# Relative cross-attention on one core: the key projection moved from the batch end into the middle of the batch, with two key buffers and reversed halves in one slot

## The chip, the cores and the metric

One core of a Trainium2 chip. The metric is the device time of one execution in microseconds (us), and the median over several executions is compared. Engines are named as in the profile: PE is TensorE (PEld its weight loads), DVE is VectorE, ACT is ScalarE, POOL is GpSimd, SP is SyncE, which issues the DMAs.

## The reference, cut to what matters

The kernel is a decoder of two layers on 16 sequences of 112 tokens, width 256, with a context of 375 rows for each sequence. It runs as six stages. The change touches one, the cross-attention of the second layer with relative positions (16 heads of 16 channels):

```python
q = (x @ Wq + bq).reshape(b, t, NUM_HEADS, HEAD_DIM)
k = (y @ Wk + bk).reshape(b, kv_t, NUM_HEADS, HEAD_DIM)
v = (y @ Wv + bv).reshape(b, kv_t, NUM_HEADS, HEAD_DIM)
content = jnp.einsum('bthd,bThd->bhtT', q + r_w_bias, k)
pe = (_sinusoid_reversed(b, kv_t, DMODEL) @ Wp + bp).reshape(b, kv_t, NUM_HEADS, HEAD_DIM)
rel = _relative_shift(jnp.einsum('bthd,bThd->bhtT', q + r_r_bias, pe))
attn = (content + rel) * (1.0 / math.sqrt(HEAD_DIM))
attn = attn * mask - 10000000000.0 * (1.0 - mask)
p = jax.nn.softmax(attn, axis=-1)
out = jnp.einsum('bhtT,bThd->bthd', p, v).reshape(b, t, DMODEL) @ Wo + bo
```

The layer norm behind it follows in the same stage. Everything is float32.

## The kernel before, in words

The stage is `relative_attention`, lines 1258 to 1730. Each engine has its own program, written out by hand, and all of them walk through the same loop: `n` from -2 to 17, and in it four **slots**, `g` from 0 to 3, of four heads each. Semaphores join the engines. At step `n` three batches (a batch is one sequence) are in work at once: the scores of batch `n`, the relative scores of batch `n + 1`, and the probabilities and values of batch `n - 1`; behind them come the output projection and norm of `n - 2`.

In a slot PE does, in this order (lines 1536 to 1562): `content(n, g)`, the products of the queries with the keys `kt` (line 1436); `turn_probs` for two chunks, transposes of finished probabilities (1489); `relative(n + 1, g)`, the products with the positions (1453); the third chunk of `turn_probs`; some small work of single slots; `values(n - 1, g)` (1503). Content and relative use the same four PSUM banks, 0 to 3, one bank for each of the four heads. Each goes in two **halves**: half 0 is banks 0 and 1, half 1 banks 2 and 3. So in a slot:

- DVE adds the loaded relative scores to the content of each half (`add`, line 1673), which frees the half's banks. Each half counts up the semaphore `add`.
- The relative matmuls of a half wait for this, and then ACT copies half 0 (line 1610, semaphore `ra`) and DVE half 1 (line 1702, semaphore `rv`) to `rel_out`, which SP stores to DRAM (1349). The shift of the relative scores comes about in storing rows of 376 and loading rows of 375; SP loads them two slots ahead of their use (1343).
- The content of the next slot waits for these copies.
- POOL multiplies the four heads' scores with the mask (1404); a slot later DVE adds the mask's offset and takes the maxima, one instruction for each head (1681); after that ACT takes the exponentials (1582), which PE transposes.

Behind slot 3 comes the **batch end**. PE runs `keys(n + 1)`, eight matmuls into banks 0 and 1 (line 1462), and then `context_values(n)`, twelve matmuls into banks 2 and 3 (1473), both from the context columns `ct`, which SP loads a batch ahead into one of two buffers (1358). ACT brings the keys to `kt` with their bias, two instructions (1640), and counts `k_sb`. DVE makes the two variants of the next queries (1662), waits for the value projection and adds its bias (`f_vm`, 1729). Then slot 0 of the next batch begins: half 0 of its content waits for `kt`, half 1 for DVE's `f_vm`, because this frees banks 2 and 3. There is one `kt`, of 128 x 2 x 375.

PE, ACT, DVE and POOL each run their own instructions in the order in which they are written. The order is nowhere planned by a program.

Of the kernel before, what the change touches and what calls it, by code (L numbers as in the profile page):

```python
# [8 lines left out]
ACT = mybir.ActivationFunctionType  # L9
AX_X = mybir.AxisListType.X  # L10

B, S, D = 16, 112, 256
T = B * S
C = 375
CP = 125
CC = C // CP
DK = D // 128
# [883 lines left out]
def relation_attention(nc, ps, a, x2, ys, slot, gate0, x4):  # L901
# [21 lines left out]
    with Scope(nc) as m:  # L923
# [58 lines left out]
        stored = [m.sem(f"d_stored{u}") for u in range(U)]  # L982
        WEIGHTS = 14 * 16

        with nc.Block() as block:
            @block.sync
            def _(sp):
# [13 lines left out]
                def hold(sem, count):  # L1001

                    sp.wait_ge(s["weights"], WEIGHTS)
                    sp.wait_ge(sem, count)
# [34 lines left out]
            def _(pe):  # L1039
                pe.wait_ge(s["weights"], WEIGHTS)  # L1040
                pe.wait_ge(s["ident"], 1)
# [100 lines left out]
            def _(dve):  # L1142
                dve.wait_ge(s["weights"], WEIGHTS)
                dve.wait_ge(s["ones"], 1)
# [113 lines left out]
def relative_attention(nc, ps, a, x4, rel_d, x5, held, loaded):  # L1258

    Q = H // 4  # L1260
    SCALE = float(HD) ** -0.5
    T_BANKS, MASK_BANK, PV_BANK = (4, 5), 6, 7
    WEIGHTS = 13 * 16
    c_cols = a["ctx_T"].rearrange("(k p) (b c) -> p k b c", p=128, b=B)
    nth = turned_order()
    with Scope(nc) as m:
# [8 lines left out]
        bk = m.sb("f_bk", [128, DK])  # L1275
# [16 lines left out]
        qc = m.sb("f_qc", [128, 2, DK, 2, S])  # L1292
        rel_out = m.sb("f_rel_out", [S, 2, 4, CW])
        rel_in = m.sb("f_rel_in", [S, Q, 4, C])
        ct = m.sb("f_ct", [128, 2, DK, C])
        kt = m.sb("f_kt", [128, DK, C])
        vm = m.sb("f_vm", [CP, CC, 2, D])
        mask = m.sb("f_mask", [S, 2, C])
        sc = m.sb("f_sc", [S, H, C])
# [10 lines left out]
        s = m.sems("f", "weights ident0 ident hm pm vzero rzero mhalf pre pos pos_sb xq qr qc k k_sb v_p v content0 content1 rel0 rel1 ra rv add mul moff nmax prob"  # L1310
                   " turned drained pv rinv rx att xb o h2 ln_stats ln_aggr ln_vare ln_rstd x5")
# [7 lines left out]
        def live(b):  # L1319

            return 0 <= b < B

        def rel_heads(b, g):

            return rel_d[b, 8 * (g // 2) + g % 2:8 * (g // 2) + 8:2]

        with nc.Block() as block:
# [60 lines left out]
            def _(pool):  # L1388
# [5 lines left out]
                pool.wait_ge(s["mhalf"], 1)  # L1394
                pool.wait_ge(s["weights"], WEIGHTS)

# [18 lines left out]
            def _(pe):  # L1415

                def content(b, g):

                    j, e, i = g // 2, g % 2, b * Q + g
                    if g == 0:  # L1420
                        pe.wait_ge(s["k_sb"], b + 1)
                        pe.wait_ge(s["qc"], b + 1)
                    for half in range(2):
                        if g:
                            if live(b + 1):
                                pe.wait_ge(s[("ra", "rv")[half]], i + Q)
                            else:
                                pe.wait_ge(s["add"], 2 * i - 1 + half)
                        elif half:
                            if b:  # L1430
                                pe.wait_ge(s["v"], b)
                            else:
                                pe.wait_ge(s["rv"], Q)
                        for r in (2 * half, 2 * half + 1):
                            rows = slice(32 * r, 32 * r + 32)
                            mm = nc.tensor.matmul(ps[0:S, r, 0:C], qc[rows, b % 2, j, e, :], kt[rows, j, :], start=True, stop=True)  # L1436
                        mm.then_inc(s[f"content{half}"], 1)

                def relative(b, g):

                    j, e, i = g // 2, g % 2, b * Q + g
                    if g == 0:
                        pe.wait_ge(s["qr"], b + 1)
                    for half in range(2):
                        if b:
                            pe.wait_ge(s["add"], 2 * (i - Q) + half + 1)
                        elif g:
                            pe.wait_ge(s[("ra", "rv")[half]], i)
                        else:
                            pe.wait_ge(s["pos_sb"], 1)  # L1450
                        for r in (2 * half, 2 * half + 1):
                            rows = slice(32 * r, 32 * r + 32)
                            mm = nc.tensor.matmul(ps[0:S, r, 0:C], qr[rows, b % 2, j, e, :], pe_t[rows, j, :], start=True, stop=True)  # L1453
                        mm.then_inc(s[f"rel{half}"], 1)

                def keys(b):

                    pe.wait_ge(got_ct[b % 2], 16 * (b // 2 + 1))
                    pe.wait_ge(s["ra"], b * Q + Q)
                    for j in range(DK):  # L1460
                        for k in range(DK):
                            mm = nc.tensor.matmul(ps[:, j, 0:C], wk[:, k, j * 128:(j + 1) * 128], ct[:, b % 2, k, :], start=k == 0, stop=k == DK - 1)
                    mm.then_inc(s["k"], 1)
# [65 lines left out]

                pe.wait_ge(s["weights"], WEIGHTS)  # L1530
                for j in range(DK):
                    for k in range(DK):
                        mm = nc.tensor.matmul(ps[:, 2 * j, 0:C], wp[:, k, j * 128:(j + 1) * 128], sin[:, k, :], start=k == 0, stop=k == DK - 1)
                mm.then_inc(s["pos"], 1)
                pe.wait_ge(s["ident"], 1)
                for n in range(-2, B + 2):
                    for g in range(Q):
                        tb, tg = (n - 1, g + 1) if g < Q - 1 else (n, 0)
                        if live(n):
                            content(n, g)  # L1540
                        if live(tb):
                            turn_probs(tb, tg, (0, 1))
                        if live(n + 1):
                            relative(n + 1, g)
                        if live(tb):
                            turn_probs(tb, tg, (2,))
                        if g == 0 and live(n - 2):
                            project_out(n - 2)
                        if g == 2 and live(n + 2):
                            pe.wait_ge(s["xq"], 16 * (n + 3))  # L1550
                            turn_rows(("xt", n + 2), xq)
                        if g == Q - 1:
                            if live(n - 2):
                                pe.wait_ge(s["x5"], n - 1)
                                turn_rows(("x5", n - 2), x[:, n % 2, :])
                            if live(n + 2):
                                project_queries(n + 2)
                            if live(n - 1):
                                pe.wait_ge(s["rx"], n)
                                turn_rows(("r", n - 1), rx)  # L1560
                        if live(n - 1):
                            values(n - 1, g)
                    if live(n + 1):
                        keys(n + 1)
                    if live(n):
                        context_values(n)

            @block.scalar
            def _(act):
# [18 lines left out]
                for j in range(DK):  # L1588
                    op = nc.scalar.activation(pe_t[:, j, :], ps[:, 2 * j, 0:C], ACT.Identity, bias=bp[:, j:j + 1])
                op.then_inc(s["pos_sb"], 1)  # L1590
                for n in range(-2, B + 2):
                    for g in range(Q):
# [4 lines left out]
                        if live(tb):  # L1597
                            i = tb * Q + tg
# [4 lines left out]
                        if live(n + 1):  # L1603
                            i = (n + 1) * Q + g
# [12 lines left out]
                        if g == Q - 1:  # L1617
                            if live(n - 2):
                                drained(held["xt"][:, :, (n - 2) * S:(n - 1) * S], ("x5", n - 2), 128, DK * S)
                            if live(n + 2):  # L1620
# [4 lines left out]
                                for j in range(DK):  # L1625
                                    op = nc.scalar.activation(q[:, j, :], ps[:, T_BANKS[nth["q", n + 2] % 2], j * S:(j + 1) * S], ACT.Identity, bias=bqs[:, j:j + 1], scale=SCALE)
# [5 lines left out]
                        if g == 0 and live(n):  # L1632
# [1 line left out]
                            if n:  # L1634
                                act.wait_ge(s["nmax"], n * Q)
                            nc.scalar.activation(ps[0:S, MASK_BANK, 0:C], mask[:, n % 2, :], ACT.Copy, bias=-1.0e10, scale=1.0e10).then_inc(s["moff"], 1)
                    if live(n + 1):
                        act.wait_ge(s["k"], n + 2)
                        for j in range(DK):
                            op = nc.scalar.activation(kt[:, j, :], ps[:, j, 0:C], ACT.Identity, bias=bk[:, j:j + 1])  # L1640
                        op.then_inc(s["k_sb"], 1)

            @block.vector
            def _(dve):
# [21 lines left out]
                def add(b, g):  # L1666

                    i = b * Q + g
                    dve.wait_ge(got_rel[g], 16 * (b + 1))
                    for half in range(2):  # L1670
                        dve.wait_ge(s[f"content{half}"], i + 1)
                        part = slice(4 * g + 2 * half, 4 * g + 2 * half + 2)
                        nc.vector.tensor_tensor(sc[:, part, :], ps[0:S, 2 * half:2 * half + 2, 0:C], rel_in[:, g, 2 * half:2 * half + 2, :], ALU.add).then_inc(s["add"], 1)  # L1673
# [11 lines left out]
                for n in range(-2, B + 2):  # L1685
                    for g in range(Q):
# [6 lines left out]
                        if live(n):  # L1693
                            add(n, g)
                        if live(n + 1):
                            i = (n + 1) * Q + g
# [26 lines left out]
                    if live(n):  # L1723
# [4 lines left out]
                        for e in range(2):  # L1728
                            op = nc.vector.tensor_tensor(vo[:, :, e, :, e, :], vp[:, :, :, e, :], vb[:, :, e, :].unsqueeze(1).broadcast_to([CP, CC, HG, HD]), ALU.add)  # L1729
# [577 lines left out]
```

## Time and profile before

| | us |
|---|---|
| median of 3 runs | 2096.74 |
| lowest, highest run | 2093.44, 2097.85 |
| the profiled execution's own time | 2092.51 |
| its span, first to last instruction | 2090.8 |
| busy in the span: PE, DVE, ACT, POOL | 1637.3, 990.8, 763.7, 416.5 |
| the relative attention's stretch, about | 990 to 1560 |
| busy in it: PE, DVE, ACT, POOL | 496.28, 372.26, 336.73, 224.19 |
| granted TensorE clock, mean of the span and of that stretch | 0.841, 0.88 |

The profile comes from one execution. Durations of matmuls are modelled at their ends. The granted clock is a share of full speed: 1.00 is 2.4 GHz, 0.50 is 1.2 GHz; the value of a stretch is the mean of the two. In a row of the timeline, the brackets tell how long the engine was idle ahead of it and what ended that.

### The profile page before, as it was taken

The page shows a single profiled execution, that of the slowest core. Times are in us where ns is not written, and L with a number is a line of the kernel's source. Part 1 is how long each engine was busy: PE and PEld are TensorE (multiplying, and loading weights), DVE is VectorE, ACT ScalarE, POOL GpSimd, SP SyncE. Part 2 cuts the span into 40 slices and gives each one's busy share as a digit, 9 for nine tenths or more (in the row PEclk, how much of TensorE's full clock was granted, in tenths as well). Part 3 has the DMA queues.
Part 4 walks back from the last instruction along what each step waited for, and adds up shares of the span by engine and source line. Part 5 has one row for each costly group of instructions (what it writes and reads, how often), then busy time and mean ns, then how long its engine had stood idle before and what let it go on. Part 6 is the DMA issues. An engine that isn't in the chain of part 4 may idle for free. (4 is left out here: it accounts for less than half of the span.)

```text
span 2090.8 us, 28373 instructions
## 1 busy us (share of the span) xinstructions
PE 1637.3 (78%) x9448; PEld 1171.6 (56%) x9448; DVE 990.8 (47%) x2734; ACT 763.7 (37%) x2281; POOL 416.5 (20%) x381
## 2 busy tenths in 40 slices
PE   5438744889457777674889888888879999999997
PEld 3327634777345555553455555555556667777664
DVE  5624440111178888883476766666741312111142
ACT  3213310111046565563365656665652111111110
POOL 0001322000300000000243434343433320001500
PEclk7658767999767776675699998989978999999998
DMA  2134436676400000001776666666647002551100
GB/s 59 44 104 128 123 104 222 225 263 214 137 5 14 9 9 9 9 9 44 209 206 175 194 179 195 184 182 182 194 152 200 24 33 75 159 157 45 47 18 18
DMA packets 188873, 238.09 MB, mean 114 GB/s; under 512 B 30130, under 2 KB 176050, under 8 KB 188268
## 3 DMA queue, kind: packets, MB, share of 16 engines
q1 hardware_dynamic: 179820, 226.56, 35.9%
q0 software_dynamic: 8960, 10.35, 1.8%
q8 instruction: 51, 0.84, 0.2%
q14 instruction: 42, 0.34, 0.1%
HBM read 170.02 MB, written 69.82 MB: 115 GB/s over the span
## 5 line engine op out<-in xcount | busy, mean ns | idle before, releaser
L1404 POOL TENSOR_TENSOR f_sc<-f_sc,f_mask 112x1500 f32<-112x1500 f32 x64 | 198.9, 3107 | 325.4 <-DVE f_sc L1673 325.4
L1582 ACT ACTIVATE f_sc<-f_sc,f_nmax 112x375 f32<-112x375 f32 x256 | 154.0, 603 | 43.9 <-DVE f_nmax L1681 43.9
L1489 PEld LDWEIGHTS ps<-f_ident,f_sc 112*125 112x125 f32 x768 | 104.2, 207 | 89.5 <-issue 73.3
L2168 DVE TENSOR_TENSOR g_h<-ps,g_sil 128x448 f32<-128x448 f32 x64 | 40.0, 625 | 205.4 <-ACT g_sil L2041 205.4
L1453 PE MATMUL ps<-f_pe,f_qr 32*112 32x375 f32 x512 | 107.4, 602 | 37.6 <-DVE f_sc L1673 33.4
L1489 PE MATMUL ps<-f_ident,f_sc 112*125 112x112 f32 x768 | 127.9, 307 | 9.5 <-ACT f_pt L1575 7.0
L1111 ACT ACTIVATE d_sc<-d_sc,d_nmax 112x112 f32<-112x112 f32 x256 | 95.3, 373 | 107.0 <-DVE d_nmax L1238 107.0
L2041 ACT ACTIVATE g_sil<-ps 128x448 f32<-128x448 f32 x64 | 34.8, 544 | 248.6 <-PE ps L1936 248.6
L1673 DVE TENSOR_TENSOR f_sc<-ps,f_rel_in 112x750 f32<-112x750 f32 x128 | 114.0, 930 | 19.1 <-PE ps L1436 18.8
L1681 DVE CUSTOM_DVE_ANT_0 f_sc<-f_sc,ps 112x375 f32<-112x375 f32 x256 | 122.8, 536 | 0.0
L1575 ACT ACTIVATE f_pt<-ps 125x448 f32<-125x448 f32 x192 | 96.4, 534 | 69.4 <-PE ps L1489 69.2
L1936 PE MATMUL ps<-xt,sg 128*128 128x448 f32 x256 | 108.5, 547 | 0.9 <-ACT g_yd L2057 0.6
L1132 ACT ACTIVATE d_rel<-d_rp,d_coef 112x112 f32<-112x112 f32 x256 | 96.8, 466 | 32.6 <-DVE d_rp L1205 32.6
L1936 PE MATMUL ps<-xt,su 128*128 128x448 f32 x256 | 107.4, 542 | 0.0
L1950 PE MATMUL ps<-sd,g_h 128*128 128x256 f32 x448 | 101.6, 379 | 0.0
L1702 DVE COPY f_rel_out<-ps 112x750 f32<-112x750 f32 x64 | 60.1, 940 | 79.1 <-PE ps L1453 77.1
L1950 PEld LDWEIGHTS ps<-sd,g_h 128*128 128x128 f32 x448 | 85.1, 190 | 21.2 <-issue 11.0
L766 PE MATMUL ps<-c_xt,c_w 128*128 128x128 f32 x672 | 90.4, 299 | 6.6 <-ACT c_xt L795 6.6
L93 POOL TENSOR_TENSOR d_agg<-d_agg,d_mhalf 112x1 f32<-112x1 f32 x32 | 17.6, 549 | 388.1 <-DVE d_agg L68 388.1
L766 PEld LDWEIGHTS ps<-c_xt,c_w 128*128 128x128 f32 x672 | 86.4, 212 | 12.4 <-ACT c_xt L795 10.1
L1436 PE MATMUL ps<-f_kt,f_qc 32*112 32x375 f32 x512 | 85.2, 616 | 5.6 <-DVE f_vm L1729 4.5
L862 DVE TENSOR_SCALAR c_ht<-ps,c_b 128x128 f32<-128x128 f32 x84 | 23.7, 345 | 132.3 <-PE ps L766 132.3
(362 smaller groups left out, 3239.4 us busy)
## 6 DMA issues: line engine op xcount, KB each, us to landing
c_w<-in_L_ffn_W SPq DMA_DIRECT2D x42, 1024.0 KB
rel<-f_rel_out SPq DMA_DIRECT2D x64, 658.0 KB, 4.3
f_rel_in<-rel SPq DMA_DIRECT2D x64, 656.2 KB, 6.1
g_rg<-in_L_ffn_rg SPq DMA_DIRECT2D x8, 1024.0 KB, 11.5
g_ru<-in_L_ffn_ru SPq DMA_DIRECT2D x8, 1024.0 KB, 12.6
g_rd<-in_L_ffn_rd SPq DMA_DIRECT2D x8, 1024.0 KB, 10.8
b_ct<-in_ctx_T SPq DMA_DIRECT2D x16, 375.0 KB
b_cr<-in_ctx SPq DMA_DIRECT2D x16, 375.0 KB
```

The costliest lines, as they stand in the source:

```text
L766: mm = nc.tensor.matmul(ps[:, bank, col:col + MT], w1[:, u, k, f * 128:(f + 1) * 128], xt[:, u, k, :], start=k == 0, stop=k == DK - 1)
L1111: op = nc.scalar.activation(sc[:, 1 - p, h, :], sc[:, 1 - p, h, :], ACT.Exp, bias=nmax[:, 1 - p, h:h + 1], accum_out=rsum[:, 1 - p, h:h + 1])
L1132: op = nc.scalar.activation(rel0[:, p, h, :], rp[:, p, 0, :], ACT.Identity, bias=coef[:, p, h, 2:3], scale=coef[:, p, h, 0:1])
L1404: nc.gpsimd.tensor_tensor(part, part, mask[:, n % 2, :].unsqueeze(1).broadcast_to([S, 4, C]), ALU.mult).then_inc(s["mul"], 1)
L1453: mm = nc.tensor.matmul(ps[0:S, r, 0:C], qr[rows, b % 2, j, e, :], pe_t[rows, j, :], start=True, stop=True)
L1489: mm = nc.tensor.transpose(ps[0:CP, t, r * S:(r + 1) * S], sc[:, 4 * g + r, c * CP:(c + 1) * CP], ident[:, :])
L1575: nc.scalar.activation(out, src.rearrange("p (k s) -> p k s", s=S), ACT.Copy).then_inc(s["drained"], 1)
L1582: op = nc.scalar.activation(sc[:, h, :], sc[:, h, :], ACT.Exp, bias=nmax[:, h:h + 1], scale=-1.0, accum_out=rsum[:, b % 2, head:head + 1])
L1673: nc.vector.tensor_tensor(sc[:, part, :], ps[0:S, 2 * half:2 * half + 2, 0:C], rel_in[:, g, 2 * half:2 * half + 2, :], ALU.add).then_inc(s ...
L1681: op = nc.vector.tensor_tensor_reduce(sc[:, h, :], sc[:, h, :], ps[0:S, MASK_BANK, 0:C], scale=-1.0, scalar=3.0e38, op0=ALU.add, op1=ALU.m ...
L1936: mm = nc.tensor.matmul(ps[:, u % 2 + bank, 0:HALF], wt[:, k, f * 128:(f + 1) * 128], xt[:, k, cols], start=k == 0, stop=k == DK - 1)
L1950: mm = nc.tensor.matmul(ps[:, 4 + i // 2, i % 2 * D:(i % 2 + 1) * D], h[:, f % 2, i * 128:(i + 1) * 128], sd[:, f, :], start=f == 0 and i ...
```

## The change

The keys of batch `n + 1` are projected at the end of slot 1 of step `n` (`KEYS_AT` is 2: the content of slot 2 comes next on PE), not at the batch end. ACT evicts them at the end of its slot 1. As slots 2 and 3 of batch `n` still read the keys of `n`, `kt` becomes two buffers. Banks 0 and 1 hold the new keys when slot 2 begins; so the content of slot 2 takes half 1 first, and half 0 waits for `k_sb`. The additions and relative matmuls of slot 2 take the same order, and the waits are counted to match. The projection now waits for `ra` of slot 1 and no more for that of slot 3.

```diff
+    KEYS_AT = 2
...
-        kt = m.sb("f_kt", [128, DK, C])
+        kt = m.sb("f_kt", [128, 2, DK, C])
...
+        def halves(g):
+
+            return (1, 0) if g == KEYS_AT else (0, 1)
...
-                    for half in range(2):
-                        if g:
+                    for half in halves(g):
+                        if g == KEYS_AT and half == 0 and live(b + 1):
+                            pe.wait_ge(s["k_sb"], b + 2)
+                        elif g:
                             if live(b + 1):
                                 pe.wait_ge(s[("ra", "rv")[half]], i + Q)
                             else:
-                                pe.wait_ge(s["add"], 2 * i - 1 + half)
-                        elif half:
+                                pe.wait_ge(s["add"], 2 * i - 1 + halves(g - 1).index(half))
+                        elif not half:
+                            pe.wait_ge(s["ra"], b * Q + Q)
+                        else:
...
-                            mm = nc.tensor.matmul(ps[0:S, r, 0:C], qc[rows, b % 2, j, e, :], kt[rows, j, :], start=True, stop=True)
+                            mm = nc.tensor.matmul(ps[0:S, r, 0:C], qc[rows, b % 2, j, e, :], kt[rows, b % 2, j, :], start=True, stop=True)
...
-                    for half in range(2):
+                    for order, half in enumerate(halves(g)):
                         if b:
-                            pe.wait_ge(s["add"], 2 * (i - Q) + half + 1)
+                            pe.wait_ge(s["add"], 2 * (i - Q) + order + 1)
+                        elif g == KEYS_AT and half == 0:
+                            pe.wait_ge(s["k_sb"], 1)
...
-                    pe.wait_ge(s["ra"], b * Q + Q)
+                    pe.wait_ge(s["ra"], b * Q + KEYS_AT)
...
-                    if live(n + 1):
-                        keys(n + 1)
+                        if g == KEYS_AT - 1 and live(n + 1):
+                            keys(n + 1)
...
-                    if live(n + 1):
-                        act.wait_ge(s["k"], n + 2)
-                        for j in range(DK):
-                            op = nc.scalar.activation(kt[:, j, :], ps[:, j, 0:C], ACT.Identity, bias=bk[:, j:j + 1])
-                        op.then_inc(s["k_sb"], 1)
+                        if g == KEYS_AT - 1 and live(n + 1):
+                            act.wait_ge(s["k"], n + 2)
+                            for j in range(DK):
+                                op = nc.scalar.activation(kt[:, (n + 1) % 2, j, :], ps[:, j, 0:C], ACT.Identity, bias=bk[:, j:j + 1])
+                            op.then_inc(s["k_sb"], 1)
...
-                    for half in range(2):
+                    for half in halves(g):
                         dve.wait_ge(s[f"content{half}"], i + 1)
```

## Rows read from the trace of the kernel before

**Rows 1.** Stretches: 13 batches, one of them; us, busy by engine, PEclk, DMA share, GB/s.

```profile
1069.89:1513.06 443.17, 392.26 (x3188) 240.14 (x3188) 305.96 (x742) 272.74 (x726) 182.55 (x91) 0.91 0.65 185
1173.73:1206.26 32.53, 29.41 (x251) 18.02 (x247) 23.48 (x58) 20.67 (x58) 14.05 (x7) 0.95 0.68 195
```

**Rows 2.** Waits from 1080 to 1480: us in total, times, longest.

```profile
DVE f_rel_out L1702 <- PE ps L1453: 57.4, 48, 1.8
...
DVE f_vm L1729 <- PE ps L1473: 44.4, 11, 4.0
```

**Rows 3.** Timeline, slots 1 and 2 of the batch from 1173.73; start, us, engine, line.

```profile
1187.69 1.78 DVE L1673 TENSOR_TENSOR f_sc<-ps,f_rel_in 112x750 f32<-112x750 f32 x2
...
1194.60 1.77 DVE L1673 TENSOR_TENSOR f_sc<-ps,f_rel_in 112x750 f32<-112x750 f32 x2
1194.71 0.61 ACT L1582 ACTIVATE f_sc<-f_sc,f_nmax 112x375 f32<-112x375 f32 x1 [1.99 <-DVE f_nmax L1681]
...
1196.42 0.27 PEld L1453 LDWEIGHTS ps<-f_pe,f_qr 32*112 32x112 f32 x4 [0.57 <-DVE f_sc L1673]
...
1197.43 0.94 DVE L1702 COPY f_rel_out<-ps 112x750 f32<-112x750 f32 x1 [1.06 <-PE ps L1453]
...
1198.76 0.90 PE L1436 MATMUL ps<-f_kt,f_qc 32*112 32x375 f32 x8
...
1200.25 1.78 DVE L1673 TENSOR_TENSOR f_sc<-ps,f_rel_in 112x750 f32<-112x750 f32 x2
```

**Rows 4.** Timeline of the batch end from 1206 to 1215.

```profile
1206.26 2.79 PE L1462 MATMUL ps<-f_ct,f_wk 128*128 128x375 f32 x8
...
1208.88 2.75 PE L1473 MATMUL ps<-f_wv,f_ct 128*125 128x256 f32 x12
1209.08 1.04 ACT L1640 ACTIVATE f_kt<-ps,f_bk 128x375 f32<-128x375 f32 x2 [2.19 <-PE ps L1462]
...
1211.67 0.39 SPq L1358 DMA_DIRECT2D f_ct<-in_ctx_T  x1
1211.67 1.02 DVE L1729 TENSOR_TENSOR f_vm<-ps,f_bv 125x384 f32<-125x384 f32 x2 [4.04 <-PE ps L1473]
...
1212.75 0.89 PE L1436 MATMUL ps<-f_kt,f_qc 32*112 32x375 f32 x4 [0.30 <-DVE f_vm L1729]
...
1213.57 1.12 PE L1489 MATMUL ps<-f_ident,f_sc 112*125 112x112 f32 x8
...
1214.62 1.00 PE L1453 MATMUL ps<-f_pe,f_qr 32*112 32x375 f32 x8
```

**Rows 5.** Timeline, slots 1 and 2 of the following batch.

```profile
1220.21 1.78 DVE L1673 TENSOR_TENSOR f_sc<-ps,f_rel_in 112x750 f32<-112x750 f32 x2
...
1224.19 0.90 PE L1436 MATMUL ps<-f_kt,f_qc 32*112 32x375 f32 x8
...
1228.08 2.44 PE L1453 MATMUL ps<-f_pe,f_qr 32*112 32x375 f32 x8 [1.67 <-DVE f_sc L1673]
...
1230.64 0.94 DVE L1702 COPY f_rel_out<-ps 112x750 f32<-112x750 f32 x1 [1.76 <-PE ps L1453]
...
1234.92 1.78 DVE L1673 TENSOR_TENSOR f_sc<-ps,f_rel_in 112x750 f32<-112x750 f32 x2 [1.38 <-PE ps L1436]
```

**Rows 6.** Two stretches, columns as in rows 1.

```profile
1191.28:1194.69 3.41, 3.41 (x33) 2.01 (x26) 3.41 (x11) 1.44 (x5) 2.12 (x2) 0.50 0.74 207
1228.90:1235.70 6.80, 6.80 (x49) 4.01 (x47) 3.68 (x11) 4.40 (x13) 3.44 (x2) 0.50 0.62 168
```

**Rows 7.** Timeline at the stage's first batch, where DVE waits for content.

```profile
1017.22 0.90 PE L1436 MATMUL ps<-f_kt,f_qc 32*112 32x375 f32 x8 [1.13 <-ACT f_kt L1640]
1018.23 1.79 DVE L1673 TENSOR_TENSOR f_sc<-ps,f_rel_in 112x750 f32<-112x750 f32 x2 [2.82 <-PE ps L1436]
```

**Rows 8.** One line's instructions: duration ns, least, median and most.

```profile
L1462 PE MATMUL ps<-f_ct,f_wk x128: 476/478/860, 1013.0 to 1515.4; 128*128 128x375 f32 x128
```

**Rows 9.** DMA issues of the stage: count, KB each, median us to landing.

```profile
f_rel_in<-rel SPq DMA_DIRECT2D x64, 656.2 KB, 6.1
f_ct<-in_ctx_T SPq DMA_DIRECT2D x15, 375.0 KB
```

## The prediction

> **What bounds the kernel now.** The change touches one stage, the relative attention, so I read that stage alone, in four views. First the stretches: 13 batches in a row, batch end to batch end, take 443.17 us, 34.09 each, in which TensorE is busy for 30.17 us, VectorE for 23.54 and ScalarE for 20.98, at a granted clock of 0.91; one batch among them takes 32.53 us at 0.95 [rows 1]. No engine is full, so a loop of waits sets the time. Second the waits: VectorE waits again and again for two things, the second pair of relative matmuls ahead of its copy (48 times), and the value projection ahead of the bias addition (11 times, 4.0 us each) [rows 2]. It hardly waits for anything else. So the path of a batch is what VectorE does in each slot (two additions, copy, four maxima), with TensorE's answers in between, and at the batch end a wait of 4 us.
>
> Third the timeline of the undisturbed batch, slot by slot. Slot 1 takes 6.91 us from addition to addition (1187.69 to 1194.60), slot 2 takes 5.65 (to 1200.25); VectorE stands still only for the 1.06 us that the relative matmuls need [rows 3]. At the batch end TensorE runs the key projection first (1206.26) and the value projection 2.62 us behind it (1208.88). VectorE has nothing left from 1207.63 on and waits 4.04 us, until 1211.67 [rows 4]. The keys of the next batch stand ahead of what VectorE waits for.
>
> Fourth the clock. In the next batch TensorE pauses 1.67 us in slot 2, waiting for the additions; then the clock is at half (1.2 GHz) from 1228.9 to 1235.7. The relative matmuls take longer, VectorE waits 1.76 us instead of 1.06 for them and 1.38 us more for the content matmuls, and slots 1 and 2 together take 14.71 us (1220.21 to 1234.92) instead of 12.56 [rows 3, 5, 6]. Three batches in four look like this. In the fourth the half clock lies earlier, around the end of slot 1, for 3.4 us (1191.28 to 1194.69), and costs VectorE nothing [rows 6]. 13 x (34.09 - 32.53) = 20.3 us is what the half clock takes in these batches [rows 1].
>
> **The change, part by part.** *Batch end.* The eight key matmuls and the two ScalarE evictions leave it. The value projection moves up by 2.62 us. VectorE is free 1.42 us before the moved-up end (1211.67 - 2.62 = 1209.05 against 1207.63), so the whole 2.62 us is gained; the remaining wait is still for the value projection, and the second half of the content matmuls still follows the bias addition (1212.75) as now [rows 4]. ScalarE no longer holds its exponentials behind the wait for the keys there; they fed nothing that was late.
>
> *Slot 2, the price.* Let a be the start of slot 1's additions. TensorE reaches the end of slot 1 at a + 3.98 (1220.21 to 1224.19) [rows 5]; call that K, the new place of the keys. Their wait for the first half of the relative copy is over by then, so they start at K.
> - Keys done for ScalarE at K + 2.82 (1206.26 to 1209.08), the copies 1.04 us more: K + 3.86 [rows 4]. ScalarE's next work is the exponentials of slot 2, ahead of which it now stands idle for 1.99 us, until a + 7.02; they start at a + 7.84, 0.8 us later, and their readers come in slot 3 [rows 3].
> - Reversed halves: the half in banks 2 and 3 goes straight behind the keys at K + 2.62 (where the value projection follows them now), and its addition starts 1.01 us later (1017.22 to 1018.23) [rows 4, 7]: a + 7.61, where now it is a + 6.91.
> - The other half waits for the copies, K + 3.91; its addition starts at a + 8.90 and ends 0.89 us later, a + 9.79.
> - Behind this wait stand in TensorE's queue the transposes and the relative matmuls. Transposes 0.82 us behind a half, the relative matmuls 1.05 behind these (1212.75, 1213.57, 1214.62) [rows 4], VectorE's copy 1.01 behind the half that it reads (1196.42 to 1197.43) [rows 3]: K + 3.91 + 0.82 + 1.05 + 1.01 = K + 6.79 = a + 10.77.
> - From copy to the next additions 2.82 us (1197.43 to 1200.25) [rows 3]: a + 13.59 instead of a + 12.56. TensorE's content matmuls of slot 3 come 2.34 us behind the later relative half (1196.42 to 1198.76), at about a + 12.2, and have 1.01 us to their addition: in time, by 0.4 us.
>
> So slot 2 loses 1.03 us and the batch gains 2.62 - 1.03 = 1.59 us at full clock. The loss could be nothing, if the copies hide wholly behind the first half's addition, or 2 us, if TensorE and not VectorE ends slot 2.
>
> *The clock.* The pause of 1.67 us in front of which the clock falls in three batches of four is the very place where 2.8 us of key matmuls go. I take it that those falls are gone. The fall of the fourth kind comes before K, and nothing ahead of it changes: I keep it for 3 batches of 13. It would then slow the first half of the keys; at half clock one takes 860 ns for 478, 1.8 times [rows 8], which over some 2 us of them makes about 1.5 us.
>
> The Trainium skill says under TensorE: Matmul & The Clock Gate, "A second HAM failure mode: psum-queue depth-cycling", that short pauses between groups of matmuls, while PSUM banks are cycled, are enough to make the clock swing between its two levels. The fall behind a pause of 1.67 us agrees. By that rule the short pauses that stay, in slots 0 and 1, could bring it down again; that is the first rival.
>
> *At no cost.* The second key buffer only takes space: its writer would otherwise overwrite keys that slots 2 and 3 still read. The waits with new counts are over when reached. No DMA moves. The next context columns are issued when the value projection is done (1211.67) [rows 4], so they too come 2.6 us earlier, and are now wanted at K, 12.5 us after the issue instead of a batch later; the stage's score loads of 656 KB land in 6.1 us and these are 375 KB [rows 9]. If that cover were gone, TensorE would stand in slot 1 with all its queue. GpSimd's mask product of slot 2 starts about 1 us later; its reader is in slot 3. The scores that SP stores in slot 2 wait for both halves of the copy, 1 us later, and are loaded a batch later.
>
> *Sum.* 13 x 1.59 = 20.7; clock 20.3, less 3 x 1.5 = 4.5 for the falls that stay; the batch before these 13 gains 1.6; the first two, at half clock and without a full pipeline, I set at nothing (within 3 us either way). Together 38.1 us. The profiled execution took 2092.51 us for a span of 2090.8: 2054.4. The median of the runs, 2096.74, lies 4.2 us higher; against it 2058.6, and I give 2059.
>
> **The rivals.** *The clock keeps falling as often, at another of TensorE's pauses* (the waits for the additions in slots 0 and 1), at the same price. For it: these pauses stay. Against it: in the batches shown the clock never falls in slot 0 today. Only 20.7 + 1.6 = 22.3 us come: 2074.
>
> *The clock falls in front of the keys in every batch*, for 6.8 us. The keys then need 5.08 us instead of 2.82 and start 0.3 late: next additions at a + 16.2, 3.6 us worse than undisturbed, less 2.62: a batch of 33.5 us, 0.55 better than the mean now; with the ends some 9 us: 2088. For it: the short fall is at this place already.
>
> *Slower: the half clock lasts from the keys to the copy of slot 2.* The same fall, but TensorE's parts of the chain (2.82 + 0.82 + 1.05 + 1.01 = 5.70) all run 1.8 times as long: copy at a + 15.3, additions at a + 18.15, 5.6 worse than undisturbed, less 2.62: 35.5 us a batch, 1.4 over the mean now, 13 x 1.4 = 18: 2115. It decides from a stretch of half clock of about 11 us; the stretches of today are 6.8 and 3.4 [rows 6], which speaks against it.
>
> *No difference*: the slot loses what the end gains, as when the columns came late or TensorE bounded slot 2 by over 2 us. Nothing in the rows shows it.
>
> **How the numbers follow.** Forecast 0.60 (2059), falls elsewhere 0.18 (2074), keys always at half clock 0.09 (2088), slower 0.08 (2115), no difference 0.05. The forecast's own bounds: slot 2 at no loss gives 13 more, no short falls 4.5 more, so 2041; slot 2 at 2 us takes 13 back, 2072. The range, 2040 to 2092, takes in the two middle rivals and leaves out the slower one and most of no difference. What a measurement can tell from no change is 0.2%, 4 us: faster 0.87, same 0.05, slower 0.08.
>
> **What would show it.** Right: batches of about 31 us; VectorE's wait for the value projection near 1.4 us; the keys right behind slot 1; in slot 2 the halves' additions apart by some 0.4 us; a granted clock above 0.95 over the batches. Wrong: half clock over the keys in most batches, a wait of TensorE for the columns ahead of the keys, VectorE waiting for content matmuls in slot 3, or a batch end that is not shorter.

## The result and the profile after

The changed kernel takes 2062.02 us (median of 4 runs, 2060.74 to 2070.54) against 2095.51 of the kernel before (4 runs). The ratio is 0.9849, interval 0.982 to 0.9877: 1.5% faster, and the range forecast held it (2059 was forecast).

The stretches first, as in [rows 1]: a batch that the clock does not disturb, one that it does, and 13 batches in a row, taken here from one bias addition of the values (`f_vm`) to another; the same 13 take 443.28 us in the kernel before, counted in this way. Columns: us, busy by engine, PEclk, DMA share, GB/s.

```profile
1109.26:1140.29 31.03, 28.05 (x248) 17.10 (x250) 23.63 (x58) 20.76 (x56) 14.05 (x7) 1.00 0.72 204
...
1394.92:1429.17 34.25, 31.27 (x248) 18.86 (x250) 23.38 (x58) 20.87 (x56) 14.04 (x7) 0.90 0.65 184
1078.23:1490.37 412.14, 373.12 (x3190) 226.94 (x3192) 305.20 (x738) 269.52 (x725) 182.74 (x91) 0.98 0.70 199
```

The undisturbed batch goes from 32.52 to 31.03 us, the clock of the 13 from 0.91 to 0.98, and the 13 together lose 31.1 us; the span loses 31.8. The waits from 1080 to 1440 answer to [rows 2]: VectorE's wait for the value projection falls from 44.4 us to 17.6 in 11 waits. The wait for the content matmuls, 12.1 us in 9 waits before (in disturbed batches), is 18.2 us in 22 waits now.

```profile
DVE f_rel_out L1713 <- PE ps L1464: 47.8, 45, 1.4
...
DVE f_sc L1684 <- PE ps L1445: 18.2, 22, 4.0
DVE f_vm L1740 <- PE ps L1484: 17.6, 11, 2.4
```

Slots 1 and 2 of an undisturbed batch, in order of time (against [rows 3, 5]). The lines have moved by 5 to 11: the additions are L1684 now, the keys L1473, their copies L1651, the content L1445, the copy to `rel_out` L1713.

```profile
1148.83 1.78 DVE L1684 TENSOR_TENSOR f_sc<-ps,f_rel_in 112x750 f32<-112x750 f32 x2
...
1152.81 2.79 PE L1473 MATMUL ps<-f_ct,f_wk 128*128 128x375 f32 x8
...
1155.53 0.89 PE L1445 MATMUL ps<-f_kt,f_qc 32*112 32x375 f32 x4
1155.63 1.03 ACT L1651 ACTIVATE f_kt<-ps,f_bk 128x375 f32<-128x375 f32 x2 [1.79 <-PE ps L1473]
1156.53 0.94 DVE L1684 TENSOR_TENSOR f_sc<-ps,f_rel_in 112x750 f32<-112x750 f32 x1 [0.74 <-PE ps L1445]
...
1156.72 0.89 PE L1445 MATMUL ps<-f_kt,f_qc 32*112 32x375 f32 x4 [0.31 <-ACT f_kt L1651]
...
1157.66 0.94 DVE L1684 TENSOR_TENSOR f_sc<-ps,f_rel_in 112x750 f32<-112x750 f32 x1 [0.19 <-PE ps L1445]
...
1159.60 0.94 DVE L1713 COPY f_rel_out<-ps 112x750 f32<-112x750 f32 x1 [1.00 <-PE ps L1464]
...
1162.42 1.78 DVE L1684 TENSOR_TENSOR f_sc<-ps,f_rel_in 112x750 f32<-112x750 f32 x2
```

With a = 1148.83 the additions of the halves start at a + 7.70 and a + 8.83, the copy at a + 10.77, the additions of slot 3 at a + 13.59. The forecast had 7.61, 8.90, 10.77 and 13.59. TensorE no longer pauses ahead of the relative matmuls of slot 2; it waits 0.31 us for the copies instead. At the end of the same batch the value projection stands directly behind slot 3's values, and VectorE waits 1.52 us for it instead of 4.04 [rows 4]:

```profile
1168.42 2.85 PE L1484 MATMUL ps<-f_wv,f_ct 128*125 128x256 f32 x12
...
1171.32 1.02 DVE L1740 TENSOR_TENSOR f_vm<-ps,f_bv 125x384 f32<-125x384 f32 x2 [1.52 <-PE ps L1484]
```

Four of the 13 batches are still disturbed, two by a half clock of 3.4 us (32.66 and 32.58 us) and two by one of 6.8 (34.24 and 34.25); none of these falls lies in slot 2, where 10 of the 13 batches had theirs before. In the long ones the clock falls around the end of slot 1, ahead of the keys, which then take 4.78 us instead of 2.79, and VectorE waits 3.95 us for slot 2's content:

```profile
1374.42 4.78 PE L1473 MATMUL ps<-f_ct,f_wk 128*128 128x375 f32 x8
...
1380.13 0.94 DVE L1684 TENSOR_TENSOR f_sc<-ps,f_rel_in 112x750 f32<-112x750 f32 x1 [3.95 <-PE ps L1445]
```

### The profile page after: what moved, and what is told of

Same layout as the page of the kernel before. It is cut to its first block and busy times, and to the rows that moved or that the text cites. A ratio compares the mean times of both kernels' runs of the same rounds, so it can differ in the third digit from the quotient of the medians.

```text
span 2059.0 us, 28373 instructions
## 1 busy us (share of the span) xinstructions
PE 1615.2 (78%) x9448; PEld 1156.2 (56%) x9448; DVE 991.7 (48%) x2734; ACT 760.0 (37%) x2281; POOL 416.8 (20%) x381
## 5 line engine op out<-in xcount | busy, mean ns | idle before, releaser
L1500 PEld LDWEIGHTS ps<-f_ident,f_sc 112*125 112x125 f32 x768 | 96.5, 193 | 82.4 <-issue 64.4
L1500 PE MATMUL ps<-f_ident,f_sc 112*125 112x112 f32 x768 | 119.3, 293 | 14.0 <-ACT f_sc L1593 7.2
L1684 DVE TENSOR_TENSOR f_sc<-ps,f_rel_in 112x750 f32<-112x750 f32 x128 | 115.4, 932 | 28.7 <-PE ps L1445 28.4
L1132 ACT ACTIVATE d_rel<-d_rp,d_coef 112x112 f32<-112x112 f32 x256 | 96.8, 467 | 32.6 <-DVE d_rp L1205 32.6
L1464 PE MATMUL ps<-f_pe,f_qr 32*112 32x375 f32 x512 | 89.3, 539 | 17.0 <-DVE f_sc L1684 13.5
L93 POOL TENSOR_TENSOR d_agg<-d_agg,d_mhalf 112x1 f32<-112x1 f32 x32 | 17.6, 549 | 389.8 <-DVE d_agg L68 389.8
L1713 DVE COPY f_rel_out<-ps 112x750 f32<-112x750 f32 x64 | 60.1, 939 | 74.3 <-PE ps L1464 74.3
L766 PEld LDWEIGHTS ps<-c_xt,c_w 128*128 128x128 f32 x672 | 87.8, 215 | 12.5 <-ACT c_xt L795 10.2
L1445 PE MATMUL ps<-f_kt,f_qc 32*112 32x375 f32 x512 | 86.3, 530 | 9.8 <-ACT f_kt L1651 4.7
```

Source lines behind the costliest of these rows:

```text
L766: mm = nc.tensor.matmul(ps[:, bank, col:col + MT], w1[:, u, k, f * 128:(f + 1) * 128], xt[:, u, k, :], start=k == 0, stop=k == DK - 1)
L1132: op = nc.scalar.activation(rel0[:, p, h, :], rp[:, p, 0, :], ACT.Identity, bias=coef[:, p, h, 2:3], scale=coef[:, p, h, 0:1])
L1500: mm = nc.tensor.transpose(ps[0:CP, t, r * S:(r + 1) * S], sc[:, 4 * g + r, c * CP:(c + 1) * CP], ident[:, :])
```

## The experiments

Theory A says that there are two gains. The keys leave the batch end and cost less where they go, and they fill the pause at which the clock fell. Theory B says that the batch end alone is the gain, while the clock holds for another reason, such as a batch of another length. Each time stands beside runs of the kernel before on the same chip.

**The batch end alone** (`e_nokeys`): the keys are projected for the first batch only, and all batches use them, so that work is left out.

```diff
...
-                    if live(n + 1):
+                    if n + 1 == 0:
                         keys(n + 1)
...
```

ScalarE's copies get the same condition, and slot 0's content waits for ScalarE's copy of slot 3 instead.

> The kernel before without the key projection and its copies in all batches but the first; all batches use the first one's keys, so that work is left out. It shows the gain of the batch end alone, with no price in slot 2. Theory A: VectorE's wait for the value projection falls from 4.0 to 1.4 us, 2.6 us a batch, 15 batches, 39 us: 2057, and the half clock in slot 2 stays, as its pause does: undisturbed batches of 29.9 us, most at 32. Theory B: with the shorter batch the clock holds here too, 18 us more: 2039.

Measured: 2051.94 against 2090.08, ratio 0.9806 (0.978 to 0.9832). The 13 batches and an undisturbed one:

```profile
1067.38:1479.19 411.81, 364.46 (x3086) 225.12 (x3088) 303.70 (x738) 257.58 (x699) 182.57 (x91) 0.89 0.72 202
...
1193.26:1223.24 29.98, 25.38 (x240) 15.62 (x242) 23.45 (x58) 19.61 (x54) 14.03 (x7) 1.00 0.74 210
```

The end is worth 32.52 - 29.98 = 2.54 us a batch. The clock keeps falling (0.89; 12 of the 13 batches have a half clock), so a shorter batch is not what holds it: theory B, in that form, is out. The 13 batches take 411.8 us, those of the changed kernel 412.1: in this stretch its keys, moved, cost as little as no keys at all, since their price in slot 2 (31.03 - 29.98 = 1.05 us a batch) comes back by the clock.

**Filling the pause, nothing moved** (`e_pad_before`, `e_wide_before`, `e_both_before`). The first puts six small matmuls into slot 2's pause; the profile counts each float32 product twice (x12), as it does the four products of the keys (x8).

```diff
+                    for _ in range(count):
+                        nc.tensor.matmul(ps[:, PV_BANK, DK * S:D], wk[:, 0, 0:128], wv[:, 0, 0:D - DK * S], start=True, stop=True)
...
+                        if g == 2 and live(n) and live(n - 1) and live(n + 1):
+                            pad(6)
                         if live(n + 1):
                             relative(n + 1, g)
```

> The kernel before, with six small matmuls more in each batch, in slot 2 between the transposes and the relative matmuls, where TensorE pauses 1.67 us; their results go to 32 PSUM columns that nobody reads, and nothing is moved. Theory A (the clock falls because of this pause, and the change cures it by filling the pause): the half clock behind the pause goes in most batches, a batch of 34.1 us comes near 32.5, and the time falls by 15 to 20 us, to 2076 to 2081. Theory B (the clock holds in the changed kernel because its batch has another length, not because the pause is filled): the half clock stays, 2096, or some us more for the added matmuls.

Measured: 2086.24 against 2090.08, ratio 0.9981 (0.9966 to 0.9995), far less than theory A said. The timeline of a batch of it shows the small matmuls in the pause, 0.41 us left of it, and the relative matmuls at half clock behind it all the same (2.44 us, as in [rows 5]):

```profile
1225.88 1.44 PE L1533 MATMUL ps<-f_wv,f_wk 128*128 128x32 f32 x12
1227.73 2.44 PE L1453 MATMUL ps<-f_pe,f_qr 32*112 32x375 f32 x8 [0.41 <-DVE f_sc L1680]
```

The clock falls in slot 2 in 6 of the 13 batches, against 10 before; in 4 it falls at the end of slot 1, twice for 13.7 us. So small matmuls in most of the pause are not enough. Next, wider matmuls, which take 2.34 us and fill the pause wholly:

```diff
-                        nc.tensor.matmul(ps[:, PV_BANK, DK * S:D], wk[:, 0, 0:128], wv[:, 0, 0:D - DK * S], start=True, stop=True)
+                        nc.tensor.matmul(ps[:, PV_BANK, D:2 * D], wk[:, 0, 0:128], wv[:, 0, :], start=True, stop=True)
...
-                            pad(6)
+                            pad(5)
```

> The kernel before with five wide matmuls (128 rows, 256 columns, the value projection's shape, some 2.3 us) in the pause of slot 2 in place of the small ones; their results go to PSUM columns that nobody reads then, and nothing is moved. Theory A2 (the clock holds when the pause is filled with work as dense as the key projection; small matmuls were not enough): the falls in slot 2 go in most of the 13 batches, mean batch 32.5 to 33 us, 2072 to 2080. Theory B2 (filling the pause does not matter, the changed kernel's clock has another cause): falls as before, 2090 within 4.

Measured: 2085.22 against 2091.23, ratio 0.9964 (0.995 to 0.9978). The clock of the 13 batches rises to 0.96 and no longer falls in slot 2, as theory A2 has it; but the time misses its 2072 to 2080. Six batches (three before) now have a fall at the end of slot 1, behind the other pause (0.81 us), and two have one in slot 3. The wide matmuls differ from the small ones both in columns and in the time that they fill; no run tells which of the two counts. The third kernel fills the pause of slot 1 too, with a chunk of transposes done three times:

```diff
+                        again = 3 if c == 1 and g == 2 and live(b + 2) else 1
-                        for r in range(4):
+                        for r in list(range(4)) * again:
                             mm = nc.tensor.transpose(ps[0:CP, t, r * S:(r + 1) * S], sc[:, 4 * g + r, c * CP:(c + 1) * CP], ident[:, :])
```

> The kernel before with both pauses filled: the five wide matmuls in slot 2 and the tripled transposes in slot 1; nothing is moved. Theory A2 (the clock falls because of these two pauses, and each fall costs what the disturbed batches show): nearly all 13 batches at 32.5 us, the half clock gone from them, 15 to 20 us under the kernel before: 2071 to 2076. Theory B2: the wide matmuls' 5 to 8 us and no more, 2083 to 2086.

Measured: 2079.01 against 2091.03, ratio 0.9944 (0.9921 to 0.9966). Its runs lie between 2071.5 and 2086.0. The 13 batches of the three kernels, in their profiles (the kernel before: 443.28 us, 0.91):

```profile
1074.46:1515.52 441.06, 403.25 (x3346) 256.65 (x3348) 303.81 (x738) 271.54 (x725) 182.86 (x91) 0.92 0.66 188
```

```profile
1077.38:1512.28 434.90, 398.53 (x3320) 253.55 (x3322) 303.01 (x738) 269.73 (x725) 182.83 (x91) 0.96 0.68 192
```

```profile
1077.66:1501.01 423.35, 396.50 (x3424) 256.57 (x3426) 303.29 (x737) 269.10 (x725) 182.71 (x91) 1.00 0.70 197
```

With both pauses filled, the profiled execution (2073.58, one of the faster ones) has no half clock in the 13 batches but at their very end, in slot 3, and 12 of them take 32.5 us each: 443.28 - 423.35 = 19.9 us, near the 20.3 that the forecast read as the clock's share. Added work, of use to nobody, makes the kernel faster: in this execution theory A2 holds against B2, and the falls go with the pauses of slots 1 and 2. The median lies between the two theories' ranges. The three slowest runs (2083 to 2086) had a granted clock of 0.851 to 0.854 over the span, the four others 0.857 or 0.858, so in them the clock was at half for longer; where, is not shown.

**Another place for the keys** (`e_keys3`): behind slot 2, reversed halves in slot 3.

```diff
-    KEYS_AT = 2
+    KEYS_AT = 3
```

> The changed kernel with the keys one slot later, behind slot 2, and the reversed halves in slot 3. The batch end is as short as in the changed kernel, and the slot with the keys pays about the same 1 us, but the pause of slot 2 stays open. Theory A: the clock falls in slot 2 in most batches as in the kernel before, and its stretch reaches the keys: batches of 33 to 34.5 us, 2080 to 2096. Theory B: the batch has the changed kernel's length, so the clock holds as there: 2062, within 4.

Measured: 2097.71 against 2090.08, ratio 1.0036 (1.0021 to 1.0051): slower than with the keys at the batch end, and worse than either theory said (2080 to 2096, and 2062). An undisturbed batch, and in it the keys and slot 3's first addition:

```profile
1177.92:1211.11 33.19, 28.11 (x248) 17.10 (x250) 23.64 (x58) 20.77 (x56) 14.07 (x7) 1.00 0.68 191
```

```profile
1197.52 2.79 PE L1473 MATMUL ps<-f_ct,f_wk 128*128 128x375 f32 x8
...
1201.24 0.94 DVE L1684 TENSOR_TENSOR f_sc<-ps,f_rel_in 112x750 f32<-112x750 f32 x1 [2.15 <-PE ps L1445]
```

The batch is 2.16 us longer than the changed kernel's although its clock is at full. VectorE waits 2.15 us for content here, 0.74 behind slot 1: in slot 1 it has a norm instruction of 1.42 us (`f_x`) between copy and maxima, in slot 2 a reciprocal of 0.24, so there is less work of its own beside which the keys can run. Later in the batch it waits 0.94 us instead of 0.21 for ScalarE's new queries, which makes up most of the rest. I had taken the price of the slot as the same 1 us: that was wrong. The pause of slot 2 stays open, and the clock of the 13 batches is 0.94: in 5 of them it falls in slot 2, in the changed kernel in none.

**The order of the two projections alone** (`e_swap2`): at the batch end, keys behind values.

```diff
-                    if live(n + 1):
-                        keys(n + 1)
                     if live(n):
                         context_values(n)
+                    if live(n + 1):
+                        keys(n + 1)
```

> The keys stay at the batch end, one buffer, but behind the value projection instead of ahead of it. Theory A (what counts is that the key matmuls leave the stretch between slot 3 and the additions of the next slot 0): VectorE's bias addition comes 2.6 us earlier, but slot 0's content now waits for key matmuls and copies, and the first addition starts 1.0 us later than in the kernel before: 15 us more, 2105, within 6. Rival (only the order of the two projections counts, since VectorE waits for the value projection): 2.6 us less a batch, some 2052.

Measured: 2099.59 against 2091.23, ratio 1.0033 (1.0016 to 1.005). VectorE's wait ahead of the bias addition is 1.52 us here as well, and it is lost again: slot 0's first addition now waits 3.30 us for content behind keys and copies. So it is not the order of the two projections alone that counts. Reversed halves in slot 0 beside this order were not measured.

```profile
1458.73 1.02 DVE L1729 TENSOR_TENSOR f_vm<-ps,f_bv 125x384 f32<-125x384 f32 x2 [1.52 <-PE ps L1473]
1461.26 1.04 ACT L1640 ACTIVATE f_kt<-ps,f_bk 128x375 f32<-128x375 f32 x2 [4.78 <-PE ps L1462]
...
1463.35 0.94 DVE L1673 TENSOR_TENSOR f_sc<-ps,f_rel_in 112x750 f32<-112x750 f32 x1 [3.30 <-PE ps L1436]
```

**Two key buffers alone** (`e_twokt`): `kt` as in the change, nothing moved.

> The kernel before with two key buffers and nothing else. Theory A: nobody waits for the one buffer today, as the keys are written when slot 3's content has been read: no difference, 2096 within 4. Rival (the one buffer holds something up at the batch end): some tenths of a us a batch, 2085 to 2091.

Measured: 2092.36 against 2093.04, ratio 0.9997 (0.9985 to 1.0009). The buffers only make the move possible.

**The usual order of halves** (`e_straight`).

```diff
-            return (1, 0) if g == KEYS_AT else (0, 1)
+            return (0, 1)
```

> The changed kernel with the halves of slot 2 in the usual order: half 0 first, which waits for the copies of the keys, half 1 behind it. Theory A: both additions start at about 8.9 us behind those of slot 1 and end at 10.7, and VectorE's copy waits for a relative half behind both: 11.7 instead of 10.8, so 1 us a batch, 13 to 15 us: 2075 to 2077. Rival: TensorE, not the additions, ends slot 2, and the order of the halves is worth nothing: 2062, within 4.

Measured: 2083.41 against 2090.08, ratio 0.9957 (0.994 to 0.9973), over 20 us behind the changed kernel. Slots 1 to 3 of an undisturbed batch:

```profile
1156.49 1.78 DVE L1684 TENSOR_TENSOR f_sc<-ps,f_rel_in 112x750 f32<-112x750 f32 x2
...
1165.39 1.78 DVE L1684 TENSOR_TENSOR f_sc<-ps,f_rel_in 112x750 f32<-112x750 f32 x2 [1.94 <-PE ps L1445]
...
1168.23 0.94 DVE L1713 COPY f_rel_out<-ps 112x750 f32<-112x750 f32 x1 [1.06 <-PE ps L1464]
...
1171.06 1.78 DVE L1684 TENSOR_TENSOR f_sc<-ps,f_rel_in 112x750 f32<-112x750 f32 x2
```

Both additions start at a + 8.90, the copy at 11.74, the next additions at 14.57, 0.98 us later than with the halves reversed, as theory A had it: 13 us. The rest, which neither theory had, is clock: the 13 batches are at 0.94. TensorE now waits 1.12 us for the copies behind the keys, but no fall lies there: 4 batches have one at the end of slot 1 and 7 have one in slot 3. Why slot 3 has so many is open.

**Transposes into TensorE's wait for the copies** (`e_between`): content half 1, the two transposed chunks, then half 0.

```diff
...
+                        split = g == KEYS_AT and live(n) and live(n + 1)
                         if live(n):
-                            content(n, g)
+                            content(n, g, 1 if split else None)
                         if live(tb):
                             turn_probs(tb, tg, (0, 1))
+                        if split:
+                            content(n, g, 0)
...
```

> The changed kernel with the two transposed chunks of slot 2 between the two content halves on TensorE, so that they fill its wait for the copies of the keys (0.9 us). Theory A: the second half comes about 0.6 us later than now, but the relative half that VectorE's copy waits for stands directly behind it instead of 1.05 us later: copy 0.4 us earlier, as the second addition then ends just before it; 13 to 14 batches, 5 us: 2057, if the clock falls no more often. Rival (the second addition, not the relative matmuls, holds slot 2): its later start costs what is gained, 2062 to 2068.

Measured: 2060.97 against 2093.04, ratio 0.9859 (0.9841 to 0.9878), no gain over the changed kernel; an undisturbed batch takes 31.53 us, 0.5 more. From a = 1179.02:

```profile
1189.38 0.93 DVE L1716 COPY f_rel_out<-ps 112x750 f32<-112x750 f32 x1
...
1191.86 0.90 PE L1445 MATMUL ps<-f_kt,f_qc 32*112 32x375 f32 x8
...
1192.87 1.78 DVE L1687 TENSOR_TENSOR f_sc<-ps,f_rel_in 112x750 f32<-112x750 f32 x2 [0.58 <-PE ps L1445]
```

The copy does come 0.41 us earlier, a + 10.36, but the later second half holds TensorE, its content for slot 3 comes 0.7 us later, and VectorE waits 0.58 us for it. TensorE had only 0.4 us in hand there, as the forecast had noted.

**The last pause of the changed kernel** (`e_turn_after`, then `after_again` and `turn_again` beside each other): the tripled transposes of slot 1 in the changed kernel, edit as above.

> The changed kernel with one chunk of slot 1's transposes done three times over (the same values to the same place), which fills the pause of 0.8 us that TensorE still has in slot 1 ahead of the relative matmuls. Theory A: the falls of the clock that remain around the end of slot 1 (4 of 13 batches, about 9 us together) come from this pause and go: 2053 to 2058. Rival (they come from elsewhere, or the transposes do not hold the clock): 2062, or a few us more, as the added work takes 1.06 us where 0.8 are free.

Measured: 2054.48 against 2093.04, ratio 0.9817 (0.9798 to 0.9837).

> The changed kernel once more, beside the version with repeated transposes on the same chip: 2056 to 2062.

> The changed kernel with one chunk of slot 1's transposes done three times, once more, beside the changed kernel on the same chip. If the pause of slot 1 is what remains of the clock's falls: 5 to 8 us under the changed kernel, intervals apart. If the first comparison was chance: the same time, within 3.

Measured on one chip: 2060.96, ratio 0.984 (0.982 to 0.986), for the changed kernel, and 2052.84, ratio 0.9808 (0.9791 to 0.9824), with the transposes: 8 us less, though the intervals still overlap a little. The 13 batches of each:

```profile
1078.61:1490.83 412.22, 373.16 (x3190) 226.97 (x3192) 305.25 (x737) 269.50 (x725) 182.68 (x91) 0.98 0.70 199
```

```profile
1076.68:1482.39 405.71, 377.23 (x3294) 235.05 (x3296) 305.79 (x737) 269.50 (x725) 182.86 (x91) 0.99 0.71 203
```

Two batches stay disturbed, by the short half clock, instead of four. In the profile of `e_turn_after`, the same kernel, there are two as well, by a half clock of 6.8 us. All four falls lie in slot 3: at the end of slot 1, where the pause is filled, none is left. This kernel is the fastest of those that compute the whole.

## Why the prediction was right

*The batch end*, 2.62 us: measured 2.54 without keys; the remaining wait is 1.52 us, forecast 1.42. *Slot 2*, 1.03 us lost: to the hundredth. *The undisturbed batch*: 31.03 where 32.53 - 1.59 gives 30.94; over 13 batches 19.4 us against 20.7. *Reversed halves* are worth 0.98 us a batch; *the second buffer* nothing; the context columns came in time, as the keys start straight behind the values (1152.81).

*The clock* is where a size was off. The step "I keep it for 3 batches of 13", at 1.5 us each, put 4.5 us for the falls that stay. There are four, two at 1.6 us and two at 3.2, together 9.6. Three lie at the end of slot 1, as many as before, but not in the same batches, so that the number was partly luck; and there the half clock can also last 6.8 us, and then it holds the keys all the way (4.78 us). The fourth, a short one from 1354.6 on, lies in slot 3, which no step had. The clock gave 20.5 - 8.8 = 11.8 us (13 batches less 13 undisturbed ones, before and after) where 15.8 were forecast; 8.8 stands for 9.6 here because the last of the 13 batches, which has no further queries to project, is 0.9 us shorter of itself. Where the first rival put the falls, at the pauses that stay, is where three of the four are. The Trainium skill's sentence on short pauses (TensorE: Matmul & The Clock Gate, "A second HAM failure mode: psum-queue depth-cycling") agrees with the traces in that pauses of 0.8 and 1.7 us go with the falls. The run with small matmuls shows that filling such a pause is not always enough, and the run with the usual order of halves that a pause of 1.12 us can pass without a fall.

*The edges* were set at 1.6 us, for the batch ahead of the 13. It gains 0.13 (28.36 us instead of 28.49), at full clock. Its slot 1 has no norm instruction yet, and VectorE waits 2.08 us for slot 2's content, not 0.74:

```profile
1064.30 0.94 DVE L1684 TENSOR_TENSOR f_sc<-ps,f_rel_in 112x750 f32<-112x750 f32 x1 [2.08 <-PE ps L1445]
```

So slots 1 and 2 are 2.39 us longer there, about what the batch end gives; it is the price that `e_keys3` met. From the first query variants of the stage to the second bias addition both kernels take the same (74.2 and 74.3 us). The last batch, which the forecast left out, takes 26.6 us instead of 28.3; it projects no keys in either kernel, and its half clocks are 6.8 us instead of 10.2. The stage begins 2.9 us later in the profile of the changed kernel, and what follows the last bias addition takes 2.0 us less; the cause of these two is open. That the edges bring 0.7 us in all, not far from 1.6, is luck.

In all 38.1 us were forecast and 33.5 came between the medians (31.8 between the profiled spans); the 13 batches account for 31.1 where 20.7 + 20.3 - 4.5 = 36.5 were forecast, 4 of the 5.4 missing being the clock's. The rival of keys always at half clock came true in two batches of 13 (34.2 us where it gave 33.5); the slower one in none.

## What to carry to other kernels

When several engines answer each other in a loop, look for work that stands in front of what the critical engine waits for, and put it where that engine is busy with its own: behind slot 1 VectorE had a norm instruction to run and the keys cost 1.0 us, one slot later they cost over 3. Give the moved work's neighbours another order, so that what does not depend on it goes first. And read TensorE's clock by stretches: a pause filled can be worth as much as a transfer of work (19.9 us in one execution here, against 19.4 for the shorter batch), and a kernel that adds idle work in the pauses (in the median 0.6% faster with both filled) measures what that is before anything is moved. A fall taken away at one pause can come up at another place, so look again at all of them.

## What the runs showed of the hardware that was not expected

Useless work made a kernel faster: with both pauses filled the clock stayed at full over 12 batches, and each took 32.5 us instead of 34.1 in the mean. Six small matmuls (1.44 us, 32 columns) in slot 2's pause left a clock of 0.92 over the 13 batches, five wide ones (2.34 us, 256 columns) in the same pause 0.96. The changed kernel's two profiles show the same four batches disturbed, with 32.66, 32.58 or 32.59, and twice 34.2 us; but the two of the kernel with tripled transposes do not agree, as one has the 8th and 10th of the 13 batches at 33.8 us and the other the 3rd and 9th at 32.6. So a fall can come back at its place, and need not. And half of a slot's content matmuls takes as long as the whole, 0.89 us against 0.90, so that two halves apart cost TensorE almost 0.9 us more.
